# A mixture-of-experts kernel whose experts' last tile gets a short form for at most 128 rows

### What is the reference?

```python
logits = flat @ gate_w + gate_b
topv, topi = lax.top_k(logits, 2)
topw = softmax(topv)
routing = zeros_like(logits).at[arange(T)[:, None], topi].set(topw)
def body(acc, params):
    W1e, b1e, W2e, b2e, we = params          # 256x1024, 1024, 1024x256, 256
    h = gelu(flat @ W1e + b1e)
    out = h @ W2e + b2e
    return (acc + out * we[:, None], None)
...
x = x + layernorm(final)
```

### What was edited?

The table now holds, for each expert, the number of its halves of 128 rows instead of its tiles. Where an expert has at least three halves and their number is odd, its last tile is run by a new copy of the tile body with `rows=128`: 128 moving columns in the first layer, 128 columns in the GELU and in the split of h, 24 instead of 48 matmuls in the second layer, one bias-and-weight step and one scatter. The semaphores that count two halves are raised by 2 (the scatter's by 32). The load of the tile, its transposes and its high and low split stay at 256 rows, and the first tile of an expert is always a full one.

```diff
--- before.py
+++ after.py
@@ -31,6 +31,7 @@
 FC = F // P
 TM = 256
 TPE = NT // TM
+TILE_BASE = 64
 MAXG = 2 * NT // TM + NE
 SG = 4
 EARLY = 2
@@ -48,7 +49,7 @@
...
@@ -803,15 +804,19 @@
                         dve.memset(keep, 1.0)
                         ch(dve.scalar_tensor_tensor(out=count, in0=iota_e[:], scalar=-float(REGION), in1=end,
                                                     op0=ALU.mult, op1=ALU.add))
-                        ch(dve.tensor_scalar(cnt_i[:, 0, :], count, float(TM - 1), None, ALU.add))
-                        ch(dve.tensor_scalar(cnt_i[:, 1, :], cnt_i[:, 0, :], int(np.log2(TM)), None,
+                        ch(dve.tensor_scalar(cnt_i[:, 0, :], count, float(TM // 2 - 1), None, ALU.add))
+                        dve.tensor_scalar(cnt_i[:, 1, :], count, float(TM - 1), None, ALU.add)
+                        ch(dve.tensor_scalar(cnt_i[:, 0, :], cnt_i[:, 0, :], int(np.log2(TM // 2)), None,
                                              ALU.arith_shift_right))
+                        ch(dve.tensor_scalar(cnt_i[:, 1, :], cnt_i[:, 1, :], int(np.log2(TM)), None,
+                                             ALU.arith_shift_right))
+                        dve.tensor_copy(halves, cnt_i[:, 0, :])
                         ch(dve.tensor_copy(tiles, cnt_i[:, 1, :]))
                         ch(dve.tensor_tensor_scan(incl, keep, tiles, 0.0, ALU.mult, ALU.add))
                         ch(dve.tensor_tensor(base, incl, tiles, ALU.subtract))
 
-                        dve.scalar_tensor_tensor(out=steer[:, C_TILES:C_TILES + NE], in0=base[0:1, :], scalar=32.0,
-                                                 in1=tiles[0:1, :], op0=ALU.mult, op1=ALU.add)
+                        dve.scalar_tensor_tensor(out=steer[:, C_TILES:C_TILES + NE], in0=base[0:1, :], scalar=float(TILE_BASE),
+                                                 in1=halves[0:1, :], op0=ALU.mult, op1=ALU.add)
 
                         g = place[:, 0:1]
                         mine, row, late, tmp = (gm[:, i, :] for i in range(4))
@@ -975,25 +980,28 @@
 
                 def expert(pair, par):
                     e = pair * 2 + par
-                    both = eng.value_load(steer[0:1, bass.ds(C_TILES + e, 1)], min_val=0, max_val=MAXG * 32 + TPE)
-                    n, base = both & 31, both >> 5
+                    both = eng.value_load(steer[0:1, bass.ds(C_TILES + e, 1)], min_val=0, max_val=MAXG * TILE_BASE + 2 * TPE)
+                    halves, base = both & (TILE_BASE - 1), both >> 6
+                    fulls = halves >> 1
                     if start:
                         start(e, pair, par, base)
-                    with eng.If(n >= 1):
+                    with eng.If(halves >= 1):
                         first(e, pair, par, base)
-                        with eng.If(n >= 2):
-                            rest = n + 3
+                        with eng.If(halves >= 3):
+                            rest = fulls + 3
                             with eng.Fori(0, 3) as v:
                                 with eng.If((rest & 3) > v):
                                     tile(e, par, base + 1 + v)
-                            with eng.If(n >= 5):
+                            with eng.If(halves >= 10):
                                 fours = base + 1 + (rest & 3)
                                 with eng.Fori(0, 3) as u:
                                     with eng.If((rest >> 2) > u + 1):
                                         with eng.Fori(0, 4) as v:
                                             tile(e, par, fours + 4 * u + v)
+                            with eng.If((halves & 1) > 0):
+                                tile(e, par, base + fulls, TM // 2)
                     if none:
-                        with eng.If(n < 1):
+                        with eng.If(halves < 1):
                             none(e, pair, par, base)
 
                 with eng.Fori(0, NE // 2 - 1) as pair:
...
-                    sp.wait_ge(y_left, (both >> 5) + (both & 31) + ONE)
-                    hold(sp, tile_in, ((both >> 5) + (both & 31)) * 16 + 32, passed)
+                    last = (both >> 6) + (((both & (TILE_BASE - 1)) + 1) >> 1)
+                    sp.wait_ge(y_left, last + ONE)
+                    hold(sp, tile_in, last * 16 + 32, passed)
...
@@ -1051,14 +1060,14 @@
                 def _(pool):
                     pool.sem_inc(y_left, ONE)
                     send_rows(pool, range(SENT_FIRST, 2 * TB))
-                    def tile(e, par, g):
-
-                        for i in range(TM // P):
+                    def tile(e, par, g, rows=TM):
+
+                        for i in range(rows // P):
                             hold(pool, y_ready, 2 * g + i + 1, passed)
                             pool.indirect_dma_start(
                                 out=sum_y, out_offset=bass.IndirectOffsetOnAxis(ap=dest[:, i:i + 1], axis=0),
                                 in_=y[:, i, :], in_offset=None,
-                                compute_op=ALU.add).then_inc(y_sent, 16)
+                                compute_op=ALU.add).then_inc(y_sent, 16 if rows == TM else 32)
                         hold(pool, y_sent, (g + 1) * 32, y_left)
 
                     def first(e, pair, par, g):
@@ -1072,19 +1081,19 @@
                         act.wait_ge(tile_turned, g + 1)
                         act.activation(xeT_hi[:], pX[:], ACT.Copy).then_inc(xeT_hi_ready, 1)
 
-                    def take_bank(par, g, bk):
+                    def take_bank(par, g, bk, rows=TM):
                         act.wait_ge(l1_done, 4 * g + bk + 1)
                         for i in range(2):
                             c = 2 * bk + i
-                            a = act.activation(h[:, c, :], pL[:, bk, i * TM:(i + 1) * TM], ACT.Gelu,
+                            a = act.activation(h[:, c, 0:rows], pL[:, bk, i * TM:i * TM + rows], ACT.Gelu,
                                                bias=b1_now[par][:, c:c + 1])
                         a.then_inc(h_ready, 1)
 
-                    def tile(e, par, g):
+                    def tile(e, par, g, rows=TM):
                         act.wait_ge(b1_taken, e + 1)
                         act.wait_ge(h_split, 4 * g + ONE)
                         for bk in range(4):
-                            take_bank(par, g, bk)
+                            take_bank(par, g, bk, rows)
                         turn_hi(g + 1)
 
                     def first(e, pair, par, g):
@@ -1142,7 +1151,7 @@
                                 for k in range(KC):
                                     col = slice(k * F + c * P, k * F + (c + 1) * P)
                                     for w, x in ((lo, xeT_hi), (hi, xeT_hi), (hi, xeT_lo)):
-                                        mm = pe.matmul(pL[:, bk, i * TM:(i + 1) * TM], w[:, 0, col], x[:, k, :],
+                                        mm = pe.matmul(pL[:, bk, i * TM:i * TM + rows], w[:, 0, col], x[:, k, 0:rows],
                                                        start=(k == 0 and w is lo), stop=(k == KC - 1 and x is xeT_lo))
                             mm.then_inc(l1_done, 1)
                         turn(g + 1)
@@ -1151,13 +1160,13 @@
                         for c in range(FC):
                             if c % 2 == 0:
                                 pe.wait_ge(h_split, 4 * g + c // 2 + 1 + ONE)
-                            for i in range(TM // P):
-                                rows = slice(i * P, (i + 1) * P)
+                            for i in range(rows // P):
+                                half = slice(i * P, (i + 1) * P)
                                 for s, w in ((h_lo, hi), (h_hi, hi), (h_hi, lo)):
-                                    mm = pe.matmul(pY[:, i, 0:D], s[:, c, rows], w[:, 1, c * D:(c + 1) * D],
+                                    mm = pe.matmul(pY[:, i, 0:D], s[:, c, half], w[:, 1, c * D:(c + 1) * D],
                                                    start=(c == 0 and s is h_lo), stop=(c == FC - 1 and w is lo))
                                 if c == FC - 1:
-                                    mm.then_inc(l2_done, 1)
+                                    mm.then_inc(l2_done, TM // rows)
 
                     def first(e, pair, par, g):
                         tile(e, par, g)
@@ -1175,12 +1184,12 @@
                         dve.wait_ge(tile_in, 16 * (g + 1))
                         dve.tensor_copy(tag[:], xt[:, :, D:XW]).then_inc(tag_saved, 1)
 
-                    def split_bank(g, bk):
+                    def split_bank(g, bk, rows=TM):
                         cs = slice(2 * bk, 2 * bk + 2)
                         dve.wait_ge(h_ready, 4 * g + bk + 1)
-                        dve.tensor_copy(h_hi[:, cs, :], h[:, cs, :]).then_inc(h_hi_ready, 1)
+                        dve.tensor_copy(h_hi[:, cs, 0:rows], h[:, cs, 0:rows]).then_inc(h_hi_ready, 1)
                         dve.wait_ge(h_hi_ready, 4 * g + bk + 1)
```

(28 more changed lines are left out.)

### What does the profiler show before the change?

One profiled execution on the slowest core, in us unless ns is written; L12 is line 12 of the kernel. 1 busy time (PEld: TensorE's weight loads), 2 busy tenths in 40 slices (PEclk: granted clock), 3 DMA queues, 4 the chain that ended last, 5 costly groups with the idle time before them and its releaser, 6 DMA issues. The chain is left out here.

```text
span 694.3 us, 14362 instructions
## 1 busy us (share of the span) xinstructions
PE 554.7 (80%) x4170; PEld 501.2 (72%) x4175; DVE 485.1 (70%) x1571; ACT 298.3 (43%) x673; POOL 182.9 (26%) x153
## 2 busy tenths in 40 slices
PE   2769788685140899999999999999999999999600
PEld 1537363552010899899999999999899999999600
DVE  4988888685540587876766667679776767796447
ACT  3564656664120546432333333257232324663260
POOL 2000170623515231232232323131222323131300
PEclk9958979798565899999999999999999999999955
DMA  9880020211205535632323223356332323532286
GB/s 289 306 285 0 9 100 15 77 46 39 84 29 194 188 49 157 168 46 46 46 47 45 52 41 52 47 136 160 74 46 46 46 46 46 157 54 50 42 279 212
DMA packets 52876, 66.79 MB, mean 96 GB/s; under 512 B 4870, under 2 KB 47340, under 8 KB 52716
## 3 DMA queue, kind: packets, MB, share of 16 engines
q1 hardware_dynamic: 37740, 46.81, 21.0%
q0 software_dynamic: 14016, 18.56, 15.5%
q10 hardware_dynamic: 1088, 1.07, 0.5%
HBM read 38.26 MB, written 28.74 MB: 97 GB/s over the span
## 5 line engine op out<-in xcount | busy, mean ns | idle before, releaser
L1079 ACT ACTIVATE h<-pL,b_now 128x256 f32<-128x256 f32 x288 | 121.2, 472 | 237.4 <-PE pL L1145 236.7
L1058 POOL DMA_INDIRECT sum_y<-y,dest x72 | 115.8, 1608 | 311.8 <-DVE y L1210 300.8
L1145 PE MATMUL pL<-xeT_hi,w_lo 128*128 128x256 f32 x576 | 162.1, 281 | 6.1 <-DVE xeT_lo L1174 3.1
L1157 PE MATMUL pY<-w_hi,h_lo 128*128 128x256 f32 x576 | 163.3, 284 | 1.1 <-DVE h_lo L1183 1.1
L1145 PE MATMUL pL<-xeT_lo,w_hi 128*128 128x256 f32 x576 | 161.0, 280 | 0.0
L1145 PE MATMUL pL<-xeT_hi,w_hi 128*128 128x256 f32 x576 | 160.9, 279 | 0.0
L1157 PE MATMUL pY<-w_hi,h_hi 128*128 128x256 f32 x576 | 160.2, 278 | 0.0
L1157 PE MATMUL pY<-w_lo,h_hi 128*128 128x256 f32 x576 | 160.1, 278 | 0.0
L1145 PEld LDWEIGHTS pL<-xeT_hi,w_lo 128*128 128x128 f32 x576 | 109.3, 190 | 8.1 <-DVE xeT_lo L1174 4.1
L1157 PEld LDWEIGHTS pY<-w_hi,h_lo 128*128 128x128 f32 x576 | 108.5, 188 | 1.6 <-DVE h_lo L1183 1.6
L1145 PEld LDWEIGHTS pL<-xeT_lo,w_hi 128*128 128x128 f32 x576 | 109.4, 190 | 0.0
(11 more groups left out here) (185 smaller groups left out, 698.3 us busy)
## 6 DMA issues: line engine op xcount, KB each, us to landing
w_stage<-w SPq DMA_DIRECT2D x16, 1024.0 KB, 8.1
xt<-sorted_x SPq DMA_DIRECT2D x38, 260.0 KB, 2.7
sum_y<-fill SPq DMA_DIRECT2D x1, 4352.0 KB, 24.7
w_stage<-sum_y SPq DMA_DIRECT2D x8, 512.0 KB, 5.3
out<-z SPq DMA_DIRECT2D x8, 512.0 KB, 3.0
x_all<-x SPq DMA_DIRECT2D x3, 1024.0 KB, 8.5
sum_y<-y,dest POOLq DMA_INDIRECT x72, 3.8
sorted_x<-fill ACTq DMA_DIRECT2D x4, 260.0 KB, 4.8
```

Of the source, the lines that this page charges most:

```text
L1058: pool.indirect_dma_start(out=sum_y, out_offset=bass.IndirectOffsetOnAxis(ap=dest[:, i:i + 1], axis=0), in_=y[:, i, :], in_offset=None, co ...
L1079: a = act.activation(h[:, c, :], pL[:, bk, i * TM:(i + 1) * TM], ACT.Gelu, bias=b1_now[par][:, c:c + 1])
L1145: mm = pe.matmul(pL[:, bk, i * TM:(i + 1) * TM], w[:, 0, col], x[:, k, :], start=(k == 0 and w is lo), stop=(k == KC - 1 and x is xeT_lo))
L1157: mm = pe.matmul(pY[:, i, 0:D], s[:, c, rows], w[:, 1, c * D:(c + 1) * D], start=(c == 0 and s is h_lo), stop=(c == FC - 1 and w is lo))
```

### How long did it take before?

| | before |
|---|---|
| median of 3 runs | 694.84 us |
| the profiled execution's own time | 696.14 us |
| its span | 694.3 us |
| PE busy | 554.7 us (80%) |
| DVE busy | 485.1 us (70%) |
| ACT busy | 298.3 us (43%) |
| POOL busy | 182.9 us (26%) |
| scatters `sum_y<-y,dest` | 72, two for each of 36 tiles |
| mean granted TensorE clock | 0.898 of full speed |

### What was expected?

TensorE was taken to set the time from first expert tile to last. For 2.5 short tiles, 6.8 + 0.5 x 1.9 - 1.5 = 6.2 us gain, rounded down to 5.8, gave 689.0 us, range 684.5 to 695.5 us.

### Did it help?

The kernel now needs 0.93% more time.

| | before | after |
|---|---|---|
| median | 695.53 us (13 runs) | 701.42 us (13 runs, 698.27 to 708.4) |
| ratio after/before | | 1.0093, 95% interval 1.0067 to 1.0119 |
| span of the profiled execution | 694.3 us | 699.6 us |
| scatters | 72 | 70 |

What follows compares the result with a forecast made beforehand.

Steps and rivals of the forecast that it cites:

- The gain of a short tile: Second layer of a short tile, on TensorE's path: 24 matmuls dropped at 0.113 us each, 2.7 us saved.
- The first layer gains nothing: First layer of a short tile: 48 matmuls stay with halved columns; next to nothing gained, as some 100 ns weight load shows.
- The rival that such matmuls cost twice as much: First layer: 128-column matmuls at twice 0.113 us, short tile 2.7 us dearer, kernel about 703 us; slower had 0.12.
- The number of short tiles: Five experts with more than one tile, each short with an even chance: 2 or 3, summed as 2.5.
- the scatter less at the very end: Very last tile, if short: its second scatter, 1.56 us and a 0.31 us gap, leaves the end.
- 0.5 x 1.9 us: Sum's term for the very last tile's second scatter and gap leaving the end, if that tile is short.
- another branch and a skipped body for each expert: Cost at each expert, with two or three small VectorE operations ahead of the first tile: together 1 to 2 us.
- rounding the gain from 6.2 to 5.8 us: Whole kernel: summed gain of 6.2 us lowered to 5.8 us for a body first met when it is needed.

### Why the prediction failed

**The cause.** The kernel became slower, by 0.93% (about 6 us), because the new tile body, copied into every engine's code for each expert, makes engines wait for instructions when they go on to the next expert. With the body in the code but never run the kernel took 712.29 us against 696.65 us, 2.4% more; with an added branch around a one-instruction body it took 697.08 us, no measurable difference. With the never-run body in VectorE's code alone it took 1.6% more, in TensorE's alone 1.7% more, and the long idle times without a visible cause (3.75 and 4.05 us on VectorE, 4.12 us on TensorE) appeared on that engine and went from the other's places. From 280.5 to 605.5 us the kernel before has no instruction packet at all; the changed kernel has eight on queue q14, two of them at the start of a 4.02 us wait of VectorE that was 0.49 us before.

The Trainium skill, in "Runtime: NRT & Kernel Launch", section "Instruction fetch mechanics", says that prefetch is sequential and that a taken branch to a page outside the window waits for its fetch. The trace agrees at these places: the instruction queues moved 31 and 14 packets in place of 20 and 12.

**What the cause explains.** Of three beats between tiles that grew, it explains the two behind experts 1 and 3, 2.56 and 4.70 us. An estimated 3.9 us of these is the clock: behind TensorE's waits of 3.30 and 4.06 us the granted clock fell from 1.00 to 0.50 of full speed, its lower level of 1.2 GHz, and 41 matmuls stood 0.213 us apart in place of 0.118. The prediction had no term for it. The third beat, 3.49 us, is open (below).

**The gain of a short tile: right.** 2.7 us for each was forecast, from 24 second-layer matmuls of 0.113 us. The two measured 2.61 and 2.94 us, of which one part shows in the short tile's beat and one in the next.

**The first layer gains nothing: right.** It was argued that a weight load of some 100 ns cannot be hidden by 128 columns. The spacing is 0.112 us with 128 columns, 0.113 or 0.118 us with 256. That the load is the reason was not tested apart. The rival that such matmuls cost twice as much did not happen; that its 703 us lies near the 701.42 us measured is chance, as the kernel is slower for another reason.

**The number of short tiles: about right.** 2.5 was the estimate, 2 is the number. The split of the last four tiles was misread as 2 and 2; it is 3 and 1, so four experts and not five could be short. The last tile is an expert's first, so the scatter less at the very end, in the sum with 0.5 x 1.9 us, could not come.

**The step that failed: "another branch and a skipped body for each expert", put at 1 to 2 us together with some small VectorE operations.** The estimate had no row behind it, and code that has to be fetched was allowed for only by rounding the gain from 6.2 to 5.8 us. Everything that stands against the saving came to 11.4 us: the kernel took 5.9 us more although 5.55 us were saved. Of that the beats show 2.56 + 4.70 us behind the skipped body, 3.49 us that is open, and 0.92 us before the first scatter. When every expert skips the body it costs 15.6 us (712.29 less 696.65). In the changed kernel two experts run it, and that is worth more than the work saved. From 712.29 us to 701.42 us, by the two ratios to before, is 1.5% or 10.2 us; 5.55 us of this is the saving. In the rest the largest part is the last tile: its beat is 17.89 us where TensorE skips the body ahead of it, 12.63 us before and 11.32 us where TensorE runs it.

The profile before gave no warning at the right places. VectorE already stood idle under "issue" 2.28, 1.41 and 1.98 us, each time at the start of an expert, but these waits grew by 0.3 us at most with the whole body and by 0.2 us with the branch alone. The long waits came where before had 0.45 to 0.56 us.

**Still open.** The third of these beats ends at the only tile of expert 5. Ahead of it GpSimd stood idle 5.94 us between two scatters of one tile, while two weight loads of 1 MB each were landing, from 599.5 us to about 608 us. Code is not shown to be the reason. Two instruction packets of q14 stand at the end, at 607.4 and 608.6 us, but the kernel whose body is never run has them too (611.4 and 612.2 us), without the wait (its beat is 12.50 us). The kernel with the short form and one loop in place of two has the wait, 6.23 us at the same scatter, without any instruction packet from 290 to 620 us. Both kernels that run short tiles have it and none of the others, so a cost of the short form itself is not ruled out there. With the one loop the short form made the kernel slower still, 714.8 us against 707.39 us without it; of that the trace shows 27 more matmuls at the lower clock in each short tile, an estimated 2.6 us each, and the rest is open. Nor is it known why merging the two full-tile loops into one, which shortens the code, cost the kernel before 1.6%: its waits of 3.53 and 2.69 us on TensorE, 5.06 and 4.31 us on VectorE hold no instruction packet.

### What carries over to other kernels?

In a kernel with run-time branches, price a rarely run special case by the code that the others must skip, on every engine, and not by the instructions that it saves: here 5.5 us of saved matmuls were bought with 10.8 us of longer beats, 7.3 us of them by waits for code and the slower clock behind these. Idle time under "issue" alone does not say that code is fetched; look at when the instruction queues move packets. A loop over experts that runs without any, as here from 280.5 to 605.5 us, is what added code can spoil. Put the body in and never run it: that one run gives the price where all skip it, before any of the savings are worked out.

### What was not expected of the hardware?

- Skipping can cost more than running. TensorE waited 4.12 to 4.22 us for the last expert's code where it skipped a short tile's 76 matmuls, 0.45 us where the body was not there, and not at all where it ran them.
- A wait of TensorE was paid twice. Behind waits of 3.30, 4.06 and 4.22 us the granted clock fell to 0.50 of full speed, and 16, 25 and 16 matmuls stood 0.213 us apart in place of 0.118.
- The cost is each engine's own: VectorE's body lifted only queue q14's instruction packets (about 8 KB each, 0.16 MB in 20), TensorE's only q8's (about 17 KB, 0.20 MB in 12).
- Shorter code was slower, with fewer instruction packets: one loop in place of two took 707.39 us against 696.65 us, with 9 and 17 packets in place of 12 and 20.
- A float32r matmul of 128x128 weights steps at 0.112 us with 128 moving columns and at 0.113 or 0.118 us with 256.
